# A two-row convolution kernel: the sum plane's product made once per row pair in two of four steps

### What does this kernel compute?

```python
x = x + fire(group_norm(x))            # 32 groups, eps 1e-5
# fire(v):
s  = relu(squeeze_w @ v + squeeze_b)           # 512 -> 64 channels, 1x1
e1 = relu(expand1x1_w @ s + expand1x1_b)       # 64 -> 256 channels, 1x1
e3 = relu(conv3x3(s, expand3x3_w) + expand3x3_b)   # 64 -> 256 channels, padding 1
fire = concatenate([e1, e3])                   # 512 channels
```

### What was edited?

In steps 1 and 2 (`FOUR`) the SUM product is made once, in the `odd` banks, and VectorE turns it into two bases in the `stage` buffer: SUM + diff in the even rows, SUM - diff in the odd rows (`base`, two adds). The `odd` banks then take the LOWER product alone and the `even` banks the UPPER product alone, and `add_even` and `add_odd` add them to the bases in place. Steps 0 and 3 stay as they were, with five planes. Two semaphores are new: `sum_done` and `base_done`.

The 1x1 tiles no longer all use the `shared` banks: tiles 2 and 4 are made in the `even` banks, tile 0 in the `odd` banks, each at a place where these are free. `SUB_OF_E1` says to which step a tile belongs. The lists of the engines are written in another order around this; GpSimd's and SP's lists stay the same.

```diff
+    FOUR = (1, 2)
-    E1_OF_SUB = [(0, 1), (2, 3), (4, 5, 6, 7), ()]
+    SUB_OF_E1 = [0, 0, 1, 1, 2, 2, 2, 2]
+    E1_IN_EVEN, E1_IN_ODD = (2, 4), (0,)
...
+        def e1_banks(j):
+            return even_banks if j in E1_IN_EVEN else odd_banks if j in E1_IN_ODD else shared_banks
...
-            def tile1(i, s, j):
+            def tile1(i, j):
...
-                wait(pe, e1_relu, i * E1S + j)
-                pe.wait_ge(diff_kept, i * SUBS + s + 1)
+                if banks is even_banks:
+                    pe.wait_ge(even_added, i * SUBS + SUB_OF_E1[j])
+                elif banks is odd_banks:
+                    wait(pe, odd_added, i * SUBS + SUB_OF_E1[j])
+                else:
+                    pe.wait_ge(diff_kept, i * SUBS + SUB_OF_E1[j] + 1)
+                    wait(pe, e1_relu, i * E1S + j)
...
+            def sum_plane(i, s):
+                wait(pe, odd_added, i * SUBS + s)
+                plane(odd_banks, s // MC, SUM, s % MC, True, True).then_inc(sum_done, 1)
+
+            def upper_plane(i, s):
+                pe.wait_ge(p_low_done, i * SUBS + s // MC * 2 + 2)
+
+                pe.wait_ge(e1_relu, i * E1S + SUB_OF_E1.index(s) + 1)
+                plane(even_banks, s // MC, UPPER, s % MC, True, True).then_inc(even_done, 1)
+
+            def lower_plane(i, s):
+                pe.wait_ge(base_done, 2 * (i * len(FOUR) + FOUR.index(s) + 1))
+                plane(odd_banks, s // MC, LOWER, s % MC, True, True).then_inc(odd_done, 1)
...
+                tile1(i, 2)
+                diff_plane(i, 1)
+                sum_plane(i, 1)
+                upper_plane(i, 1)
+                tile1(i, 3)
+                lower_plane(i, 1)
+
+                tile1(i, 4)
+                diff_plane(i, 2)
+                sum_plane(i, 2)
+                if has_next:
+                    group_means(i + 1)
+                tile1(i, 5)
+                upper_plane(i, 2)
+                if has_next:
+                    group_spread(i + 1)
+                tile1(i, 6)
+                lower_plane(i, 2)
+                tile1(i, 7)
...
+            def base(m, k, s):
+
+                i, block = m * PER_LOOP + k, stage[(k * SUBS + s) % STAGES][:, :, :]
+                dve.wait_ge(diff_kept, i * SUBS + s + 1)
+                stage_free(m, k, s)
+                dve.wait_ge(sum_done, i * len(FOUR) + FOUR.index(s) + 1)
+                dve.tensor_tensor(of_parity(block, 0), pixels(odd_banks), diff[:, :, :, :],
+                                  ALU.add).then_inc(base_done, 1)
+                dve.tensor_tensor(of_parity(block, 1), pixels(odd_banks), diff[:, :, :, :],
+                                  ALU.subtract).then_inc(base_done, 1)
```

More of the change, by code:

```diff
@@ L273, in bias_shift, with plane @@
                 last.then_inc(shift_done, 1)
-            def plane(banks, g, n, c, start, stop):
+            def plane(banks, g, n, c, start, stop, part=slice(0, 9)):
                 todo = []
@@ L281, in plane @@
                              (w3_low[:, n, tap], p_high[g], dx)]
-                for step, (w, layout, dx) in enumerate(todo):
+                for step in range(len(todo))[part]:
+                    w, layout, dx = todo[step]
                     begin = n * RP * PW + dx
@@ L301, in tile1 @@
                         half = slice(h * S, (h + 1) * S)
-                        last = pe.matmul(shared_banks[:, h, 0:QC], w[half], layout[half, begin:begin + QC],
+                        last = pe.matmul(banks[:, h, 0:QC], w[half], layout[half, begin:begin + QC],
                                          start=step == 0, stop=step == len(todo) - 1)
@@ L307, in diff_plane @@
                 pe.wait_ge(p_low_done, i * SUBS + s // MC * 2 + 1)
-                wait(pe, e1_relu, i * E1S + sum(len(tiles) for tiles in E1_OF_SUB[:s]))
+                wait(pe, e1_relu, i * E1S + sum(of < s for of in SUB_OF_E1))
                 wait(pe, diff_kept, i * SUBS + s)
                 plane(shared_banks, s // MC, DIFF, s % MC, True, True).then_inc(diff_done, 1)
-            def upper_rows(i, s, part):
-                if part == 0:
-                    wait(pe, even_added, i * SUBS + s)
-                    plane(even_banks, s // MC, SUM, s % MC, True, False)
-                else:
-                    pe.wait_ge(p_low_done, i * SUBS + s // MC * 2 + 2)
-                    plane(even_banks, s // MC, UPPER, s % MC, False, True).then_inc(even_done, 1)
@@ L328, in period @@
                 i, b = m * PER_LOOP + k, k % 2
-                for s in range(SUBS):
-                    tiles = list(E1_OF_SUB[s])
-                    if has_next and s == 2:
-                        group_means(i + 1)
-                    if has_next and s == SUBS - 1:
-                        bias_shift(i + 1)
-                        for n in range(QUARTERS):
-                            squeeze(i + 1, 1 - b, n)
-                    diff_plane(i, s)
-                    upper_rows(i, s, 0)
-                    if has_next and s == 2:
-                        group_spread(i + 1)
-                    if len(tiles) > 2:
-                        tile1(i, s, tiles.pop(0))
-                    upper_rows(i, s, 1)
-                    if tiles:
-                        tile1(i, s, tiles.pop(0))
-                    lower_rows(i, s, 0)
-                    if tiles:
-                        tile1(i, s, tiles.pop(0))
-                    lower_rows(i, s, 1)
-                    if tiles:
-                        tile1(i, s, tiles.pop(0))
+                diff_plane(i, 0)
@@ new lines, in period @@
+                tile1(i, 5)
[5 more added lines that the diff above has]
+                tile1(i, 7)
+                if has_next:
+                    bias_shift(i + 1)
+                    for n in range(QUARTERS):
+                        squeeze(i + 1, 1 - b, n)
+                diff_plane(i, 3)
+                upper_rows(i, 3)
+                lower_rows_sum(i, 3)
```

90 lines of the change are left out of this document (58 added, 32 removed).

### Where does the old version spend its time?

One profiled execution on the slowest core, in us unless ns is written; L12 is line 12 of the kernel. 1 busy time (PEld: TensorE's weight loads), 2 busy tenths in 40 slices (PEclk: granted clock), 3 DMA queues, 4 the chain that ended last, 5 costly groups with the idle time before them and its releaser, 6 DMA issues.

```text
span 1631.8 us, 39324 instructions
## 1 busy us (share of the span) xinstructions
PE 1574.4 (96%) x15360; PEld 1346.3 (83%) x15360; DVE 1101.1 (67%) x2176; ACT 814.1 (50%) x1057; POOL 1140.1 (70%) x603
## 2 busy tenths in 40 slices
PE   3599999999999999999999999999999999999997
PEld 1588899888899888889888889888889888798887
DVE  4866676766676766676776676776676776567742
ACT  0354555554555554555554555554555554455554
POOL 4666876666776666776666786666786666766667
PEclk9799999999999999999999999999999999999999
DMA  8277777677777677867677867677877777767734
GB/s 293 101 265 288 271 263 253 244 267 287 275 258 258 242 269 283 278 240 275 243 270 279 280 240 271 244 272 277 282 252 258 248 267 278 247 234 260 249 139 178
DMA packets 140619, 415.16 MB, mean 254 GB/s; under 512 B 8592, under 2 KB 8976, under 8 KB 140432
## 3 DMA queue, kind: packets, MB, share of 16 engines
q1 hardware_dynamic: 70800, 207.05, 38.2%
q10 hardware_dynamic: 69632, 205.54, 32.9%
HBM read 207.03 MB, written 205.52 MB: 253 GB/s over the span
## 4 chain that ended last, share of the span: by engine, by line
PE 94%; DVE 3%; issue 1%; POOL 1%; ACT 0%; DMA 0%; POOLq 0%; ACTq 0%; DVEq 0%
PE odd L286 25%; PE even L286 25%; PE squeeze L255 21%; PE shared L286 13%; PE shared L302 9%; DVE pieces L583 2%; PE squeeze L263 1%; PE squeeze L267 1%; PE squeeze L272 0%; POOL stage L515 0%; DVE p_low L654 0%; DMA image<-x_dram 0%; DVE planes L647 0%; DVE planes L644 0%; POOL image L507 0%
## 5 line engine op out<-in xcount | busy, mean ns | idle before, releaser
L515 POOL TENSOR_TENSOR stage<-stage,image 128x784 f32<-128x784 f32 x256 | 499.9, 1953 | 246.3 <-ACT stage L418 246.3
L507 POOL TENSOR_TENSOR image<-e_kept,image 128x784 f32<-128x784 f32 x256 | 503.3, 1966 | 102.5 <-ACT e_kept L410 102.5
L583 DVE BATCH_NORM_STATS2 pieces<-image 128x6 f32<-128x392 f32 x1024 | 492.5, 552 | 16.2 <-DMA image<-x_dram 16.2
L410 ACT ACTIVATE e_kept<-shared,e_bias 128x784 f32<-128x784 f32 x256 | 234.5, 916 | 250.0 <-PE shared L302 246.0
L418 ACT ACTIVATE stage<-stage,e_bias 128x784 f32<-128x784 f32 x256 | 242.8, 948 | 230.5 <-DVE stage L670 154.5
L255 PE MATMUL squeeze<-image,wsq 128*64 128x392 f32 x2048 | 347.9, 498 | 0.0
L255 PEld LDWEIGHTS squeeze<-image,wsq 128*64 128x64 f32 x2048 | 146.3, 138 | 180.7 <-issue 180.7
L670 DVE TENSOR_TENSOR stage<-odd,diff 128x784 f32<-128x784 f32 x128 | 124.6, 974 | 213.4 <-PE odd L286 213.2
L286 PE MATMUL even<-p_high,w_low 64*128 64x398 f32 x1536 | 265.2, 341 | 0.0
L286 PE MATMUL odd<-p_low,w_high 64*128 64x398 f32 x1536 | 264.8, 340 | 0.0
L286 PE MATMUL odd<-p_high,w_low 64*128 64x398 f32 x1536 | 264.6, 340 | 0.0
(11 more groups left out here) (64 smaller groups left out, 1973.2 us busy)
## 6 DMA issues: line engine op xcount, KB each, us to landing
image<-x_dram SPq DMA_DIRECT2D x256, 784.0 KB, 7.1
out_dram<-image ACTq DMA_DIRECT2D x128, 784.0 KB, 4.6
out_dram<-stage ACTq DMA_DIRECT2D x128, 784.0 KB, 5.7
image<-expand_w_dram SPq DMA_DIRECT2D x2, 576.0 KB, 11.6
wsq_raw<-squeeze_w_dram SPq DMA_DIRECT2D x1, 128.0 KB, 13.2
image<-expand_w_dram SPq DMA_DIRECT2D x2, 64.0 KB, 12.4
averager<-group_mean_dram SPq DMA_DIRECT2D x1, 64.0 KB, 10.2
sq_bias_raw<-squeeze_b_dram SPq DMA_DIRECT2D x2, 0.2 KB, 9.8
```

Of the source, the lines that this page charges most:

```text
L410: act.activation(e1_kept[j % 2][:, :, :], shared_banks[:, :, 0:QC], ACT.Relu, bias=e_bias[:, c:c + 1]).then_inc(e1_relu, 1)
L507: pool.tensor_tensor(res, e1_kept[j % 2][:, :, :], res, ALU.add).then_inc(e1_out, 1)
L515: pool.tensor_tensor(rows_of, rows_of, x_rows, ALU.add).then_inc(e3_out, 1)
L583: dve.bn_stats(pieces[:, k, 2 * q + h, :], images[b][:, k, h, q * QC:(q + 1) * QC]).then_inc(pieces_done, 1)
```

### How long did it take before?

| | |
|---|---|
| three runs | 1633.26, 1633.26, 1633.88 us, median 1633.26 |
| profiled execution | 1633.59 us, span of instructions 1631.8 us |
| mean granted TensorE clock | 0.991 of full speed |
| TensorE (PE) busy | 1574.4 us, 96% |
| GpSimd (POOL), VectorE (DVE), ScalarE (ACT) | 1140.1, 1101.1, 814.1 us |
| moved by DMA | 415.16 MB, 254 GB/s mean |

### What was predicted before the run?

TensorE's number of matmuls was taken to set the steady time. 1633.6 - 105.0 (planes) + 15.5 (bias wait) + 1 (step 1 base adds) + 0 + 2 (program ends) = 1547 us, range 1528 to 1574.

### Did it help?

New time over old: 0.951, so faster.

The changed kernel takes 1553.18 us (four runs, 1550.67 to 1555.28) against 1633.26 us: a ratio of 0.951, 95% interval 0.9496 to 0.9524. The prediction was 1547 (1528 to 1574). The profiled execution took 1555.28 us, its instructions 1553.5, against 1633.59 and 1631.8 before, so the profile shows a difference of 78.3 us.

The account below looks back on a forecast made before the run.

Parts of the forecast that it names:

- The planes: Steps 1 and 2 make four planes in place of five: 2 x 32 planes of 1.64 us off the path, 105.0 us.
- Hand-over 3: From group_spread to bias_shift, the next image's bias chain takes 3.66 against TensorE's 3.16: 0.50 wait, 31 times, 15.5 us.
- the full gain: Rival: the bias chain is no later than TensorE, or tile waits swallow it: 1528.6 us; chance 0.17.
- Hand-over 1: Base adds of step 1 to lower_plane(1): 2.35 us against TensorE's 2.37, even; 1 us in all (0 to 10).
- There are four of these: VectorE can only be late at a hand-over between engines, and the new order has four such places.
- Hand-over 2: Base adds of step 2, behind the small products of norm_means: 2.8 us against TensorE's 3.6, covered by 0.8.
- hand-over 4: GpSimd's queue, from the end of tile 3 to tile 7: 10.27 us against TensorE's 10.70, covered by 0.43, no cost.
- The two ends: At both ends of the program the pipeline fills with a slightly tighter chain: 2 us, between -2 and 6.
- VectorE's sum: 128 more adds of 0.89 us, 114 us more, 1215 in all, under 80% of a shorter run: not the bound.
- The clock: Rival: each of TensorE's 31 new waits lowers the granted clock, as one 2.48 us wait did: 1600 us; chance 0.06.
- The loads: Rival: later-issued chunk (1, 2) loads exceed 9.5 us, paid 31 times; 1693 us at twice the median; chance 0.04.

Follow-up runs that it names:

- run with the later store: Changed kernel with half a squeeze quarter ahead of bias_shift and step 2's store in ScalarE's list moved behind the squeeze's unloading: 1548.34 us.
- the moved statistics: Changed kernel with 15 images in the loop body, one pair of squeeze calls ahead of bias_shift, VectorE's chunk (1, 2) statistics moved behind combine: 1580.91 us.
- the best version: Changed kernel with half a squeeze quarter ahead of bias_shift, step 2's store behind the squeeze's unloading, and 15 images in the loop body: 1528.04 us.
- the filled kernel: Kernel before the change with 29 tiny float32 matmuls on TensorE ahead of the first image: 1646.52 us (1.0078).

### Why the prediction held, and where it was off

**The planes: right.** 1152 matmuls fewer, 1.64 us a plane as before, and 105 us of gain, of which the other terms take back their share.

**Hand-over 3, the bias: right in mechanism, too large by a quarter or a third.** 0.50 us an image was predicted. The typical image is 46.19 - 45.59 = 0.6 above the full gain (48.87 - 2 x 1.64); less the two bubbles, 0.06 and 0.15, the wait is 0.39, and by the pairs' spacing it is 0.34: 11 to 12 us in place of 15.5. The chain took 3.58 where 3.66 was put, and TensorE had 3.24 of work where 3.16 was put, as the small product follows the tile after 0.27 and not 0.18. The run with the later store gained 0.36 an image from the wait's removal. What was called free behind it, `norm_bias` and the two adds, is free only as they stand: 1.1 us later made an image 1.0 longer, and not because their banks are wanted, but through GpSimd and a store in ScalarE's queue.

**Hand-over 1: right to a few hundredths.** No cover, 0.06 us an image in place of 0.03: 2 us where 1 was put.

**"There are four of these": wrong.** There is a fifth, `add_odd(1)` to `sum_plane(2)`: the change puts a chunk of statistics ahead of this add, and `sum_plane(2)` needs its banks. It costs 0.15 an image, 4.6 us. (With 15 images in the body the 0.15 stand at hand-over 1 and next to nothing here: the two share one slack of VectorE.) The words on VectorE's order had it in plain sight; the sum had no term for it.

**Hand-over 2: right; hand-over 4: no cost, but no cover either.** Neither shows in the list of waits. GpSimd's adds in the chain took about what was said, and the slow ones (2.37, 2.65) stood at the head of the image, as the earlier trace rows had it. But the cover of 0.43 is gone: the relu of tile 6 ends 2.53 us after `group_spread` in most images, and the tile behind it then starts its second pair some 0.1 late, 0.2 in some. It stays free only because it falls into the bias wait. The chain was counted as if GpSimd were free when its first add is due. In the seventeenth image ScalarE's relu ahead of that add ends at 821.53, and the add starts only at 822.18, because GpSimd has been at `s_low` and an earlier add without a pause.

**The two ends: a size missed, and a place forgotten.** The first image and the end gave 7.0 us where two images' planes are worth 6.6, so the ends cost nothing, where the sum added 2. But the images at the loop's edges took back 9.2, for which the sum had nothing: the steady image was multiplied by 31 as if the loop had no branch. That is the step that failed, and it is about the size of the miss, 8.3 us against the profiled execution. The other misses nearly cancel, which is luck: the bubble without a term (4.6) by the bias wait that was put too large (some 4), and the rest by the ends. The branches of before gave no warning, as they cost next to nothing. But the loop's end did: two images behind it are 6.8 us too long, and the wait of 2.48 us at 1414.71 belongs to the first of them. The prediction asked what this wait does to the clock and not what it comes from. That the branches of before are cheap by their place in the program was for the runs to show.

**VectorE's sum: too small.** 1215 us were predicted, 1262.9 measured. Of the 48 us that were missed, 26 are `low`: 128 operations with a mean of 1.21 us in place of 1.01. It did not become the bound as a sum, but the moved statistics showed that it has little room.

**The rivals.** The clock: a window in the steady part shows 1.00 with the bias wait in it, on the same columns as the earlier trace rows:

```profile
825.00:850.00 25.00, 24.94 (x214) 17.60 (x212) 20.74 (x43) 11.98 (x18) 15.56 (x9) 1.00 0.95 354
```

Behind the first image it fell to the lower level (0.50) twice before the end: behind the gap of one branch (2.2 us from start to start, at 992) and at a wait of 2.7 us ahead of 1368. The bias waits left it at 1.00, and in the run with all tiles in the shared banks waits of about 1 us left the mean at 0.991. The Trainium skill (TensorE: Matmul & The Clock Gate, A second HAM failure mode: psum-queue depth-cycling) tells of a kernel whose frequent micro-idles between groups of matmuls made the gate swing between its levels. In the steady part of these two runs the waits did not. The loads: VectorE waited 25.6 us for them in all, TensorE never. The full gain, 1528.6, was out of reach for the change as it stands; the best version comes to it by other means.

### What carries over to other kernels?

When the bound engine gets shorter work, list every hand-over on the lists as they now stand, and every instruction queued behind one that waits, stores included: that is where 33 us went for a wait of 0.4. Price the branches of a loop apart from its steady part, and look at the place of the body in the program: useless filler in idle time moved one kernel by 8 us one way and another by 13 the other way. A gain that is paid in full (1.64 us a plane, 0.36 for the bias) shows in the image time at once, even where the total hides it behind such losses.

### What did the runs show of the hardware?

TensorE can run dry behind a branch back with no engine to blame, and the place of the loop body decides: 116 instructions more ahead of it cost two gaps of 1.6 to 1.9 us, start to start, at each of three branches, and 13.3 us in all. The traces point to the fetching of the program. Packets of 16384 bytes arrive on the instruction queue (q8) around every branch, and in each of the 18 gaps that come 10 to 12 matmuls into a loop body, in six kernels, TensorE goes on 2.26 to 2.66 us after such a packet started (after: 429.81 and 432.15). The gap at the branch itself, in the filled kernel, is the branch instruction: it took 2.98 to 3.07 us there, where in before it took 0.37 to 0.40, and ended 2.32 to 2.38 after a packet started. In before such a packet starts behind each branch too, and TensorE does not stop. The Trainium skill (Advanced Engine Details and Errata, ISA Cache) gives a cache line of 16 KB as 256 instructions. That a gap marks the end of such a block fits these times, but the block's borders were not measured.

With one call for one half of the array ahead, the halves of the next product ran 0.69 us apart; with whole pairs ahead they started together.

In the loop body VectorE's chain of small steps was 0.09 us longer than behind it (3.58 against 3.49 from `group_spread` to `bias_shift`), with the same list. Inside, the thresholds of its waits are computed as the loop runs; whether that is the reason was not tried.
